# TensorE's order around the last tile of a recommendation model: products moved around transposes, and the last output half in two pieces

### What does this kernel compute?

```python
x = relu(relu(relu(dense_x @ bot_w0.T + bot_b0) @ bot_w1.T + bot_b1) @ bot_w2.T + bot_b2)
ly = vmap(lambda W, idx: W[idx])(emb_W, lS_i)          # 26 tables of 12500 rows, 128 wide
T = concatenate([x[:, None, :], transpose(ly, (1, 0, 2))], axis=1)
Z = einsum('bid,bjd->bij', T, T)
R = concatenate([x, Z[:, _LI, _LJ]], axis=1)           # 128 + 351 = 479
z = relu(R @ top_w0.T + top_b0)                        # 1024
z = relu(z @ top_w1.T + top_b1)                        # 1024
p = sigmoid(z @ top_w2.T + top_b2)
```

### What does the change do?

In the last phase with turns (tile 14 worked on, tile 15 turned), part 5 of tile 14 stands ahead of the last turn, and the list for tile 15 begins with what is left, part 6, ahead of the dots. Part 7 of tile 14 moves from behind the pairs to ahead of them, and the x part is cut in two halves around the flat transposes. For this tile the first layer's sums go to the two banks of the turns (`turned`) and no longer to B. The transposes of z stand among products: the first one between the fourth and the fifth product of the second half of the first layer, the second one behind part 0. The second 512 outputs of the last layer are made as two pieces of 256 columns, one in C and one in B, with 24 products each, and each piece is weighed on its own; the sums of the first piece are added to the first half's while TensorE makes the second.

```diff
            ("tile", FIRST[BEFORE_PAIRS:])]
-LAST = ([s for s in PHASE if s[0] not in ("turn", "x in vecs", "x")]
-        + [("part", 5), ("part", 6), ("part", 7)])
+PHASE_15 = PHASE[:-1] + [("part", 5), PHASE[-1]]
+LAST = [("left", 6), ("dot", 0), ("dot", 1), ("dot", 2), ("dot", 3), ("left", 7), ("pairs", 0), ("pairs", 1),
+        ("x half", 0), ("flat",), ("x half", 1), ("weigh left",), ("flat part", 0), ("flat front", 1), ("z turn", 0),
+        ("flat back", 1), ("part", 0), ("z turn", 1), ("part", 1), ("part", 2), ("part", 3)] + [
+        ("piece", n) for n in range(4)]
 def freed_by(steps, at):
...
             return pair.rearrange("p (q h g) -> p h q g", q=4, h=2)[:, tile.half]
+        def top0_of(i, c):
+            return turned[c][:, :, :].rearrange("p f s -> p (f s)") if i.number == NT - 1 else B[:, c, :]
+        def piece_of(e):
+            return (C[:, 1, 0:TOP // 4], B[:, 0, 0:TOP // 4])[e]
         def zt_in(c):
...
                         last.then_inc(flat_high, 1)
-                    elif kind == "flat part":
+                    elif kind in ("flat part", "flat back"):
                         act.wait_ge(top0_filled, i.count(2, n[0] + 1))
-                        nc.scalar.activation(z_rows[:, n[0], :], B[:, n[0], :], ACT.Relu).then_inc(z_kept, 1)
+                        nc.scalar.activation(z_rows[:, n[0], :], top0_of(i, n[0]), ACT.Relu).then_inc(z_kept, 1)
                     elif kind == "z turn":
...
             for n in range(2, NT):
-                phase(PHASE, Tile(n), Tile(n - 1))
+                phase(PHASE_15 if n == NT - 1 else PHASE, Tile(n), Tile(n - 1))
             phase(LAST, None, Tile(NT - 1))
...
             last.then_inc(probs_made, 1)
-            act.wait_ge(half_logit_made, 1)
-            act.wait_ge(weighed_made, 2 * NT)
-            nc.scalar.activation(probs_last[:, :], sums[:, 1:2], ACT.Sigmoid, bias=half_logit[:, :])\
+            act.wait_ge(half_logit_made, 2)
+            act.wait_ge(weighed_made, 2 * NT + 1)
+            nc.scalar.activation(probs_last[:, :], sums[:, 2:3], ACT.Sigmoid, bias=half_logits[:, 1:2])\
               .then_inc(last_probs_made, 1)
...
                     ALU.max, ALU.mult, accum_out=sums[:, c:c + 1]).then_inc(weighed_made, 1)
+            def weigh_piece(e, i):
+                some = slice(e * (TOP // 4), (e + 1) * (TOP // 4))
+                dve.wait_ge(top1_filled, i.count(2, 2 + e))
+                nc.vector.tensor_tensor(piece_of(e), piece_of(e), b1_rows[:, 1, some], ALU.add)\
+                  .then_inc(hidden_made, 1)
+                dve.wait_ge(hidden_made, i.count(2, 2 + e))
+                nc.vector.scalar_tensor_tensor(
+                    weighed[:, some], piece_of(e), 0.0, w2_rows[:, 1, some],
+                    ALU.max, ALU.mult, accum_out=sums[:, 1 + e:2 + e]).then_inc(weighed_made, 1)
             def logit(i, column):
...
                             dve.wait_ge(weighed_made, i.count(2, 1))
-                            nc.vector.tensor_tensor(half_logit[:, :], sums[:, 0:1], cols[:, COL_LAST:COL_LAST + 1],
-                                                    ALU.add).then_inc(half_logit_made, 1)
-                    elif kind == "x part" and before is not None:
+                            nc.vector.tensor_tensor(half_logits[:, 0:1], sums[:, 0:1],
+                                                    cols[:, COL_LAST:COL_LAST + 1], ALU.add).then_inc(half_logit_made, 1)
+                    elif kind in ("x part", "weigh left") and before is not None:
                         weigh(1, before)
                         logit(before, column)
-                    elif kind == "part" and n[0] == 7:
-                        weigh(1, i)
+                    elif kind == "piece" and n[0] % 2 == 1:
+                        weigh_piece(n[0] // 2, i)
+                        if n[0] == 1:
+                            dve.wait_ge(half_logit_made, 1)
+                            dve.wait_ge(weighed_made, i.count(2, 2))
+                            nc.vector.tensor_tensor(half_logits[:, 1:2], half_logits[:, 0:1], sums[:, 1:2], ALU.add)\
+                              .then_inc(half_logit_made, 1)
             for part, steps in OPENING:
...
                 return slice(c * (TOP // 2), (c + 1) * (TOP // 2))
-            def x_part():
-                for c in range(2):
-                    split_product(B[:, c, :], [(x[:, 0, :], x[:, 1, :])], [parts_of(w_top0, 0, outputs(c))],
-                                  last=False)
-            def flat_part(c, i):
+            def x_part(i, c):
+                split_product(top0_of(i, c), [(x[:, 0, :], x[:, 1, :])], [parts_of(w_top0, 0, outputs(c))], last=False)
+            def flat_part(c, i, terms=slice(0, 9)):
                 chunks = [flat_a[:, :, 0, :], flat_a[:, :, 1, :], flat_b]
-                for k, values in enumerate(chunks):
-                    for s in range(2):
-                        nc.tensor.matmul(B[:, c, :], values[:, 0, :], w_top0[:, s, 1 + k, outputs(c)],
-                                         start=False, stop=False)
-                if c == 0:
-                    pe.wait_ge(flat_low, i.count(2, 2))
-                for k, values in enumerate(chunks):
-                    last = nc.tensor.matmul(B[:, c, :], values[:, 1, :], w_top0[:, 0, 1 + k, outputs(c)],
-                                            start=False, stop=k == 2)
-                last.then_inc(top0_filled, 1)
+                every = ([(k, values[:, 0, :], s) for k, values in enumerate(chunks) for s in range(2)]
+                         + [(k, values[:, 1, :], 0) for k, values in enumerate(chunks)])
+                for n, (k, values, s) in list(enumerate(every))[terms]:
+                    if n == 6 and c == 0:
+                        pe.wait_ge(flat_low, i.count(2, 2))
+                    last = nc.tensor.matmul(top0_of(i, c), values, w_top0[:, s, 1 + k, outputs(c)],
+                                            start=False, stop=n == 8)
+                if terms.stop == 9:
+                    last.then_inc(top0_filled, 1)
             def turn_z(c):
...
                 if j % 4 == 3:
+                    last.then_inc(top1_filled, 1)
+            def top1_piece(j):
+                some = slice(j // 2 * (TOP // 4), (j // 2 + 1) * (TOP // 4))
+                for at in range(j % 2 * 12, j % 2 * 12 + 12):
+                    k, zs, ws = products[at]
+                    last = nc.tensor.matmul(piece_of(j // 2), z0[:, zs, k, :], w_top1[:, k, ws, outputs(1)][:, some],
+                                            start=at == 0, stop=at == len(products) - 1)
+                if j % 2 == 1:
                     last.then_inc(top1_filled, 1)
...
                             pe.wait_ge(low_made, TOP0_RAWS + 4)
-                        x_part()
+                        for c in range(2):
+                            x_part(i, c)
+                    elif kind == "x half":
+                        if n[0] == 0:
+                            pe.wait_ge(x_high, i.count(1, 1))
+                            pe.wait_ge(x_low, i.count(1, 1))
+                        x_part(i, n[0])
                     elif kind == "flat part":
                         if n[0] == 0:
                             pe.wait_ge(flat_high, i.count(2, 2))
                         flat_part(n[0], i)
+                    elif kind == "flat front":
+                        flat_part(n[0], i, slice(0, 4))
+                    elif kind == "flat back":
+                        flat_part(n[0], i, slice(4, 9))
                     elif kind == "z turn":
...
                         top1_part(n[0])
+                    elif kind == "piece":
+                        if n[0] == 0:
+                            pe.wait_ge(weighed_made, i.count(2, 0))
+                        top1_piece(n[0])
             pe.wait_ge(const_made, 3)
```

More of the change, by code:

```diff
@@ L185, in dlrm @@
         weighed = sb("weighed", [P, TOP // 2], F32)
-        sums = sb("sums", [P, 2], F32)
+        sums = sb("sums", [P, 3], F32)
         b1_rows = sb("b1_rows", [P, 2, TOP // 2], F32)
@@ L190, in dlrm @@
         probs = sb("probs", [P, BATCH // P], F32)
-        half_logit, probs_last = sb("half_logit", [P, 1], F32), sb("probs_last", [P, 1], F32)
+        half_logits, probs_last = sb("half_logits", [P, 2], F32), sb("probs_last", [P, 1], F32)
         rows = sb("rows", [P, NT, TABLES], I32)
@@ L700, in _ @@
             for n in range(2, NT):
-                phase(PHASE, Tile(n), Tile(n - 1), Tile(n - 2), n - 2)
+                phase(PHASE_15 if n == NT - 1 else PHASE, Tile(n), Tile(n - 1), Tile(n - 2), n - 2)
             phase(LAST, None, Tile(NT - 1), Tile(NT - 2), NT - 2)
```

### Where does the old version spend its time?

How to read it: one execution, slowest core, us unless ns; L and a number is a source line. 1 busy time by engine, 2 the same in 40 slices (tenths; PEclk the granted TensorE clock), 3 DMA queues, 4 the chain that set the end, 5 groups by cost and what they waited for, 6 DMA issues and landing times.

```text
span 553.6 us, 10568 instructions
## 1 busy us (share of the span) xinstructions
PE 519.4 (94%) x3192; PEld 441.6 (80%) x3192; DVE 270.6 (49%) x584; ACT 229.4 (41%) x505; POOL 388.2 (70%) x414
## 2 busy tenths in 40 slices
PE   3999789999999999999998989999998999989996
PEld 2788669898989888787877878798887889788875
DVE  7798774353544444353444435344442545343442
ACT  4467645343433424252533424353432435334341
POOL 6777777777777777777777777777777777777100
PEclk9999899999999999999999999999998999999999
DMA  7675743333333333333333333333333333333100
GB/s 161 167 206 127 211 88 57 53 56 55 54 55 55 58 54 55 54 57 53 55 54 55 55 55 55 55 56 55 55 53 58 53 55 56 54 54 54 20 0 2
DMA packets 21193, 37.18 MB, mean 67 GB/s; under 512 B 10913, under 2 KB 12321, under 8 KB 21137
## 3 DMA queue, kind: packets, MB, share of 16 engines
q0 software_dynamic: 13024, 26.70, 31.2%
q1 hardware_dynamic: 7872, 9.61, 6.0%
q10 hardware_dynamic: 240, 0.20, 0.1%
HBM read 36.46 MB, written 0.01 MB: 66 GB/s over the span
## 4 chain that ended last, share of the span: by engine, by line
PE 46%; POOL 32%; issue 12%; DVE 3%; DMA 3%; ACT 3%; POOLq 0%; DVEq 0%; ACTq 0%
POOL ring L401 32%; PE banks L854 14%; PE banks L795 12%; PE banks L711 7%; PE turned L729 4%; PE banks L830 3%; DMA ring<-tables,rows 3%; PE banks L804 3%; PE banks L835 2%; PE banks L813 1%; PE banks L770 1%; ACT z_rows L497 1%; ACT w_top L426 1%; DVE h L647 1%; DVE w_top L585 1%
## 5 line engine op out<-in xcount | busy, mean ns | idle before, releaser
L401 POOL DMA_INDIRECT ring<-tables,rows x407 | 387.0, 951 | 126.1 <-issue 120.7
L854 PE MATMUL banks<-w_top,z 128*128 128x512 f32 x768 | 197.1, 403 | 2.8 <-ACT z L500 1.0
L854 PEld LDWEIGHTS banks<-w_top,z 128*128 128x128 f32 x768 | 139.3, 189 | 32.7 <-ACT z L500 5.2
L795 PEld LDWEIGHTS banks<-vecs 128*123 128x123 f32 x1024 | 114.1, 188 | 2.9 <-ACT vecs L432 1.3
L795 PE MATMUL banks<-vecs 128*123 128x104 f32 x1024 | 115.0, 270 | 1.1 <-ACT vecs L432 1.1
L663 DVE COPY dots<-banks 32x208 f32<-32x208 f32 (+1 forms) x128 | 67.7, 529 | 71.6 <-PE banks L795 69.8
L432 ACT ACTIVATE vecs<-turned 128x512 f32<-128x512 f32 (+1 forms) x56 | 56.6, 1012 | 111.0 <-PE turned L729 110.7
L481 ACT ACTIVATE dots<-banks 32x208 f32<-32x208 f32 x128 | 67.9, 531 | 70.2 <-PE banks L795 68.8
L592 DVE COPY vecs<-turned 128x512 f32<-128x512 f32 (+1 forms) x56 | 56.0, 999 | 49.7 <-PE turned L729 49.1
L729 PE MATMUL turned<-ident,ring 128*128 128x128 f32 x407 | 62.9, 275 | 13.0 <-DMA ring<-tables,rows 9.0
L729 PEld LDWEIGHTS turned<-ident,ring 128*128 128x128 f32 x407 | 48.6, 142 | 24.5 <-issue 18.8
(11 more groups left out here) (72 smaller groups left out, 390.0 us busy)
## 6 DMA issues: line engine op xcount, KB each, us to landing
spare<-tables SPq DMA_DIRECT2D x1152, 0.5 KB
ring<-tables,rows POOLq DMA_INDIRECT x407, 3.4
staged<-top_w SPq DMA_DIRECT2D x12, 512.0 KB, 4.3
staged<-bot_w SPq DMA_DIRECT2D x1, 512.0 KB, 3.8
b_rows<-top_b SPq DMA_DIRECT2D x1, 512.0 KB, 5.7
w_rows<-top_w SPq DMA_DIRECT2D x1, 512.0 KB, 7.0
staged<-dense SPq DMA_DIRECT2D x6, 64.0 KB, 2.4
staged<-dense SPq DMA_DIRECT2D x3, 128.0 KB, 4.1
```

The lines of the kernel that those rows point to most:

```text
L401: nc.gpsimd.indirect_dma_start(out=ring[:, f, :], out_offset=None, in_=table_rows, in_offset=bass.IndirectOffsetOnAxis(ap=rows[:, k, f:f + ...
L795: last = nc.tensor.matmul(dot_banks[n][0:DOT_ROWS, g // 4, g % 4 * P:g % 4 * P + 4 * TABLES], group.rearrange("p q f -> p (q f)")[:, 0:DOT ...
L854: last = nc.tensor.matmul(C[:, c, :], z0[:, zs, k, :], w_top1[:, k, ws, outputs(c)], start=at == 0, stop=at == len(products) - 1)
```

### How long did it take before?

| what | value |
|---|---|
| time, median of 3 runs | 555.2 us (554.77 to 555.79) |
| time of the profiled execution | 555.26 us |
| span of the profiled execution | 553.6 us |
| TensorE (PE) busy | 519.4 us, 94% of the span |
| VectorE (DVE) / ScalarE (ACT) busy | 270.6 us (49%) / 229.4 us (41%) |
| GpSimd (POOL) busy | 388.2 us (70%) |
| chain that ended last, by engine | PE 46%, POOL 32%, issue 12%, DVE, DMA and ACT 3% each |
| granted TensorE clock, mean | 0.993 of full speed |

### What did the forecast say?

Behind the last gather TensorE alone was taken to set the end: 0.72 + 0.6 + 0.55 − 0.4 − 0.3 = 1.2 us off, giving 554.0 us, range 553.1 to 555.4; faster 0.52, same 0.38, slower 0.10.

### What happened to the run time?

Run time stayed within half a per cent, down by 0.22%.

The changed kernel takes 553.77 us (median of 20 executions, 552.86 to 556.13), the kernel before 555.16 us beside it (554.14 to 555.93). The ratio is 0.9978 with a 95% interval of 0.9969 to 0.9986: 1.39 us of medians, between 0.8 and 1.7 us off by the interval. The forecast of 554.0 us and its 1.2 us were met.

The account below looks back on a forecast made before the run.

Parts of the forecast that it names:

- The last turn: At tile 15's last turn: its 0.72 us wait for gathered rows goes, as part 5 now stands there.
- The z turns: At the second z turn: its 0.49 us wait for z's rows goes, with about 0.1 us around it.
- The new waits: At the pair and flat copies: three products beside each instead of six, 0.2 us new wait each, 0.4 together.
- The last outputs in two pieces: At the end: VectorE's two passes, halved to 256 columns, save 0.55 us; 48 products instead of 24 cost 0.3 us.
- The rival in which a product of 256 columns takes the 0.188 us: Last products can't hide weight loads: 9.0 instead of 5.5 us, ending at 557.2 us; slower had chance 0.10.
- nothing ahead of 516 us changes: Before the stretch behind the last gather: the kernel's timeline up to 516 us stays as it was.

### Why the predicted time was right, and where a step of it was off

The kernel became 1.39 us faster (555.16 to 553.77 us, ratio 0.9978, interval 0.9969 to 0.9986), against a forecast of 1.2 us and 554.0 us. The main cause is that TensorE alone sets the end once the last rows have been gathered, and that the change fills gaps of TensorE there and shortens the passes behind it: between the profiles of before and after, 1.75 us of gaps and passes went (0.70, 0.52 and 0.53), and 0.55 us came back (0.24 and 0.31) as new waits and smaller products, 1.20 us in all. That this sum meets the forecast to a few hundredths is in part luck: the forecast had 0.16 us too much for the new waits and 0.08 us too much for the z turns, and these errors have opposite signs.

**The last turn.** The forecast was that six products ahead of the last turn cover its 0.72 us wait for gathered rows. Between the two profiles the stretch up to the dots became 0.70 us shorter, and 0.69 us with the last outputs in one piece again. Two runs that put work back behind the last turns bear it out: with six products put back the ratio to the kernel before was 0.9985, and with twelve 1.0011, 1.4 us more for 1.4 us of products, with a wait of 1.77 us for rows in the trace. It isn't a constant, though: with the six products put back, a profile in which TensorE came late, as it did in that of the changed kernel, showed no wait there at all, and the time was only 0.0007 (0.4 us) above the changed kernel's, with overlapping intervals. So the step that failed is the size of this term as one for every execution: it took the wait of one profile, 0.72 us, where another has none.

**The z turns.** Forecast: 0.6 us from products between the transposes, as ScalarE's copy of z then runs beside TensorE. Measured: 0.52 us between the two profiles. With the two transposes put together again, the 0.49 us wait came back, and the stretch grew by 0.54 us. The forecast left out a new wait of 0.21 us ahead of the first z turn, where four products are a little short of the copy.

**The new waits.** Forecast: 0.4 us, since only half as many products now stand beside the copies ahead of the flat transposes and ahead of the first layer. Measured: the weight loads wait 0.25 and 0.34 us for ScalarE there, but the stretch became only 0.24 us longer. This term was too large by 0.16 us.

**The last outputs in two pieces.** Forecast: 0.55 us less at the end, 0.3 us more for 48 products of 256 columns. Measured: the time from the last add to the sigmoid fell from 1.53 to 1.00 us, and the products took 0.31 us more. The 48 loads and products came every 0.120 us (5.75 us from add to add for 48), 6 ns above half of the 0.227 us of the 24 wide ones (5.44 us); with one piece of 512 put back the trace had both numbers of the kernel before again (5.44 and 1.53 us). So the halving is worth 0.2 us net. The forecast's 0.229 us for a wide product isn't the 11.16 us of its row divided by 48 (0.2325 us), as the row also holds the tail of the last product; 0.229 is close to the 0.227 measured.

The rival in which a product of 256 columns takes the 0.188 us that one weight load lasts in the records, which would have ended at 557.2 us, is ruled out by that spacing. The Trainium skill, in "TensorE: Matmul & The Clock Gate", section "LDWEIGHTS (loading the stationary operand)", gives a load as its columns divided by 1.2, in ns: 107 ns for 128 columns, an estimate by that page. The trace agrees, in so far as 0.120 us leave room for it beside a product, and the 0.188 us of a record are then not what it occupies.

What stays open: the 1.2 us of the stages lie within the measured interval of 0.8 to 1.7 us, but their distance from the 1.39 us of the medians isn't explained. The forecast held that nothing ahead of 516 us changes. The last gather was issued at 514.21 us in the one profile of the kernel before and at 513.53 to 513.78 us in the five profiles with the change or most of it; 0.3 to 0.7 us of that are there at the 53rd gather already (71.84 us before, 71.18 to 71.51 us in the five), in a part of the kernel that the change leaves as it was. Whether that is chance isn't shown, and where TensorE waits for the last rows it counts in the time. The single undone parts moved the time by 0.0006 to 0.0009 of it, too little to size each by time; together they make 0.0022, the size of the whole gain.

### What carries over to other kernels?

When one engine sets the end behind the last load, put work that doesn't depend on that load ahead of it, and keep just enough behind it to cover the next copy: the wait is found in the trace, and work put into it is free in so far as it fits. Interleave transposes with products wherever a transpose waits for another engine's copy, and count how many products a copy needs: the four ahead of the first z turn ended 0.2 us before the copy did. Halving the last output shortens the serial passes behind it, but the smaller products take back more than half of that (0.31 of 0.53 us).

### What did the runs show of the hardware?

In three of the six profiles TensorE's clock fell for some 3 us shortly ahead of the last turns, and where it falls decides what it costs. Busy time by stretch of the changed kernel (us; busy us of PE, PEld, DVE, ACT and POOL, each with the count of instructions that ran in the stretch or reached into it; granted clock; DMA share; GB/s):

```profile
484.00:487.00 3.00, 1.67 (x8) 1.31 (x9) 1.03 (x1) 0.59 (x1) 2.39 (x3) 0.88 0.42 55
487.00:488.00 1.00, 1.00 (x4) 0.81 (x3) 0.00 (x0) 0.02 (x1) 0.70 (x2) 0.50 0.55 67
488.00:489.00 1.00, 1.00 (x5) 0.81 (x4) 0.00 (x0) 0.00 (x0) 0.69 (x2) 0.50 0.32 39
489.00:490.00 1.00, 1.00 (x8) 1.00 (x8) 0.00 (x0) 0.00 (x0) 0.69 (x2) 0.66 0.42 54
490.00:491.00 1.00, 1.00 (x12) 1.00 (x11) 0.00 (x0) 0.00 (x0) 0.86 (x1) 1.00 0.42 57
```

The row of the timeline with the six products of 512 columns behind the last turn of tile 14:

```profile
486.13 2.79 PE L879 MATMUL banks<-w_top,z 128*128 128x512 f32 x6
```

The same stretches and products with one piece of 512 columns put back, in an execution that kept its clock there:

```profile
484.00:487.00 3.00, 1.61 (x10) 1.30 (x11) 1.03 (x1) 0.54 (x1) 2.39 (x3) 1.00 0.39 53
487.00:488.00 1.00, 1.00 (x8) 0.87 (x7) 0.00 (x0) 0.09 (x1) 0.70 (x2) 1.00 0.42 51
```

```profile
486.18 1.64 PE L881 MATMUL banks<-w_top,z 128*128 128x512 f32 x6
```

While the granted clock was mostly 0.50, the lower of the two levels (1.2 GHz), the six products took 2.79 us, against 1.64 us at 1.00. Both executions turned the last rows of tile 14 within 0.06 us of each other (485.96 and 486.02 us), after waits of 1.1 us, for gathered rows, and 0.6 us in each; the next turn came at 494.32 and 492.80 us, so the fall cost 1.6 us. What decides between the two isn't shown, as the waits ahead are alike. In the kernel before the fall came at 420 to 430 us, and by 516 us TensorE was waiting for gathers again, so that it didn't show at the end. In the changed kernel's profile it came 30 us before the last turns, which left them no wait: TensorE reached the turn before the last at 517.02 us, where it did at 516.01 us with one piece put back. The profiled execution of the changed kernel took 0.84 us more than its median.
